# A transformer stack on eight cores: layer norm at once or a chunk later, and ELU on ScalarE or VectorE

## The edit

In attention A, ELU + 1 is computed as exp(-relu(-x)) + max(x, 0) in place of exp(min(x, 0)) + max(x, 0): the first operation moves from VectorE to ScalarE and reads PSUM there. The copies of V (`vbuf`) and of the context (`cch`) out of PSUM move from VectorE to ScalarE. In all three places with a deferred layer norm, `emit_ln` is issued straight behind its own chunk's epilogue. In attention B's projection, the residual tile `x3f` is one buffer in place of two, and from the third output tile the matmuls wait for everything that VectorE was given so far, in place of the tile two before.

```diff
@@ -315,7 +315,7 @@
                             self.wt(16)
                             e_k = st.inc(T.matmul(ppk[half][:, :], self.ones_r16[:, 0:128],
                                                   wka_b[:, hs], start=False, stop=True))
-                            self.w(T, sv, v_free[half])
+                            self.w(T, ss, v_free[half])
                             for kt in range(NT):
                                 self.wt(8 + kt)
                                 T.matmul(ppv[half][:, :], self.xnt[kt][:, sl], wva[kt][:, hs],
...
@@ -323,26 +323,27 @@
                             self.wt(17)
                             e_v = st.inc(T.matmul(ppv[half][:, :], self.ones_r16[:, 0:128],
                                                   wva_b[:, hs], start=False, stop=True))
-                            self.w(V, st, e_k)
+                            self.w(Sc, st, e_k)
+                            self.w(Sc, sv, te_free[ei])
+                            Sc.activation(tm[ei][:, :], ppk[half][:, :], AF.Relu, scale=-1.0)
+                            Sc.drain()
+                            tm_free[ei] = ss.inc(Sc.activation(tm[ei][:, :], tm[ei][:, :],
+                                                               AF.Exp, scale=-1.0))
                             self.w(V, ss, tm_free[ei])
                             self.w(V, st, kbuf_cons)
-                            self.w(V, sv, te_free[ei])
                             V.drain()
-                            e_m = sv.inc(V.tensor_single_scalar(tm[ei][:, :], ppk[half][:, :],
-                                                                0.0, ALU.min))
-                            self.w(Sc, sv, e_m)
-                            tm_free[ei] = ss.inc(Sc.activation(tm[ei][:, :], tm[ei][:, :], AF.Exp))
-                            self.w(V, ss, tm_free[ei])
                             k_free[half] = sv.inc(V.scalar_tensor_tensor(
                                 kbuf[tt][:, hs], ppk[half][:, :], 0.0, tm[ei][:, :],
                                 op0=ALU.max, op1=ALU.add))
                             te_free[ei] = k_free[half]
                             ei ^= 1
-                            self.w(V, st, e_v)
-                            self.w(V, st, kbuf_cons)
-                            v_free[half] = sv.inc(V.tensor_copy(vbuf[tt][:, hs], ppv[half][:, :]))
+                            self.w(Sc, st, e_v)
+                            self.w(Sc, st, kbuf_cons)
+                            v_free[half] = ss.inc(Sc.activation(vbuf[tt][:, hs],
+                                                                ppv[half][:, :], AF.Copy))
                     e_tiles = sv.n
                     self.w(T, sv, e_tiles)
+                    self.w(T, ss, ss.n)
                     for dt in range(NT):
                         for eh in range(2):
                             b = (dt * 2 + eh) % 2
...
@@ -440,19 +439,18 @@
                         e_q = st.inc(T.matmul(
                             ppa[b][:, :], wqa_b[:, ot * 128:ot * 128 + 128],
                             self.ones512[:, :], start=False, stop=True))
-                        if ot == 1 and pend_ln[0] is not None:
-                            pend_ln[0]()
-                            pend_ln[0] = None
-                        self.w(V, st, e_q)
+                        self.w(Sc, st, e_q)
+                        self.w(Sc, sv, te_free1[ei])
+                        Sc.activation(tm[ei][:, :], ppa[b][:, :], AF.Relu, scale=-1.0)
+                        Sc.drain()
+                        e_e = ss.inc(Sc.activation(tm[ei][:, :], tm[ei][:, :],
+                                                   AF.Exp, scale=-1.0))
+                        self.w(V, ss, e_e)
                         V.drain()
-                        e_m = sv.inc(V.tensor_single_scalar(tm[ei][:, :], ppa[b][:, :],
-                                                            0.0, ALU.min))
-                        self.w(Sc, sv, e_m)
-                        e_e = ss.inc(Sc.activation(tm[ei][:, :], tm[ei][:, :], AF.Exp))
-                        self.w(V, ss, e_e)
                         qfree[b] = sv.inc(
                             V.scalar_tensor_tensor(qch[ot][:, :], ppa[b][:, :], 0.0,
                                                    tm[ei][:, :], op0=ALU.max, op1=ALU.add))
+                        te_free1[ei] = qfree[b]
                         ei ^= 1
                     e_qdone = sv.n
                     self.w(T, sv, e_qdone)
...
@@ -468,15 +466,15 @@
                     e_z = sv.inc(V.tensor_copy(r_z16[:, :], r_z[:, :]))
                     for et in range(NT):
                         b = et % 2
-                        self.w(T, sv, cfree[b])
+                        self.w(T, ss, cfree[b])
                         for dt in range(NT):
                             ins = T.matmul(ppb[b][:, :], KV16[dt][:, et * 128:et * 128 + 128],
                                            qch[dt][:, :], start=(dt == 0), stop=(dt == NT - 1))
                         e_c = st.inc(ins)
-                        self.w(V, st, e_c)
-                        cfree[b] = sv.inc(V.tensor_copy(cch[et][:, :], ppb[b][:, :]))
-                    e_cdone = sv.n
-                    self.w(T, sv, e_cdone)
+                        self.w(Sc, st, e_c)
+                        cfree[b] = ss.inc(Sc.activation(cch[et][:, :], ppb[b][:, :], AF.Copy))
+                    e_cdone = ss.n
+                    self.w(T, ss, e_cdone)
                     self.w(T, sv, e_z)
                     e_zb = st.inc(T.matmul(pzb[:, :], self.ones_rf[:, :], r_rz[:, :],
                                            start=True, stop=True))
...
@@ -511,21 +507,11 @@
                     self.lq_on(self.sr,
                                self.scr1[:, cols].rearrange("(t p) s -> p t s", p=128),
                                x1f[:, :].rearrange("p (t s) -> p t s", s=512))
-
-                    def mk_ln(cc0, eep):
-                        def go():
-                            self.w(V, sv, eep)
-                            self.w(Sc, sv, eep)
-                            e_ln = self.emit_ln(x1f, xb, xsq, self.xnt, cc0,
-                                                pstats, ppt[0], ppt[1])
-                            ep_evt[NT - 2] = max(ep_evt[NT - 2], e_ln)
-                            ep_evt[NT - 1] = max(ep_evt[NT - 1], e_ln)
-                            ln_evt[0] = e_ln
-                            ln_ss[0] = self.ss.n
-                        return go
-                    pend_ln[0] = mk_ln(c0, e_ep)
-                if pend_ln[0] is not None:
-                    pend_ln[0]()
+                    self.w(V, sv, e_ep)
+                    self.w(Sc, sv, e_ep)
+                    e_ln = self.emit_ln(x1f, xb, xsq, self.xnt, c0, pstats, ppt[0], ppt[1])
+                    ep_evt[NT - 2] = e_ln
+                    ep_evt[NT - 1] = e_ln
                 self.barrier()
 
     def ffn(self, src_dram, dst_dram, do_ln, tag):
...
@@ -592,9 +575,6 @@
                         self.w(Q, sv, e_ep_prev)
                         e_x = self.load_chunk_f32(xf, src_dram, ch * 512)
                     self.w(T, self.shh[gi], e_hb)
-                    if g == 0 and pend_ln[0] is not None:
-                        pend_ln[0]()
-                        pend_ln[0] = None
                     for ot in (3, 4, 5, 6, 7, 0, 1, 2):
                         if g == 0:
                             self.w(T, sv, pyo_free[ot])
...
@@ -625,19 +603,11 @@
                            dst_dram[:, cols].rearrange("(t p) s -> p t s", p=128),
                            x2f[:, :].rearrange("p (t s) -> p t s", s=512))
                 if do_ln:
-                    def mk_ln(cc0, eep):
-                        def go():
-                            self.w(V, sv, eep)
-                            self.w(Sc, sv, eep)
-                            e_ln = self.emit_ln(x2f, xb, xsq, self.xnt, cc0,
-                                                pyo[0], pyo[1], pyo[2])
-                            pyo_free[0] = pyo_free[1] = pyo_free[2] = e_ln
-                            ln_evt[0] = e_ln
-                            ln_ss[0] = self.ss.n
-                        return go
-                    pend_ln[0] = mk_ln(ch * 512, e_ep)
-            if pend_ln[0] is not None:
-                pend_ln[0]()
+                    self.w(V, sv, e_ep)
+                    self.w(Sc, sv, e_ep)
+                    e_ln = self.emit_ln(x2f, xb, xsq, self.xnt, ch * 512,
+                                        pyo[0], pyo[1], pyo[2])
+                    pyo_free[0] = pyo_free[1] = pyo_free[2] = e_ln
         self.barrier()
 
     def attn_b(self):
...
@@ -977,54 +941,36 @@
                 self.w(T, sv, ybn_evt[b])
                 for ot in range(NT):
                     pb_ = ot % 2
-                    self.w(T, sv, ep_ot[ot - 2] if ot >= 2 else pr_free[ot])
+                    self.w(T, sv, sv.n if ot > 1 else 0)
```

(36 more changed lines are left out.)

## What the kernel has to compute

```python
def _L0_attn_a_ref(x, Wq, bq, Wk, bk, Wv, bv, Wo, bo):   # linear attention
    Q = jax.nn.elu(x @ Wq.T + bq) + 1.0
    K = jax.nn.elu(x @ Wk.T + bk) + 1.0
    V = x @ Wv.T + bv
    KV = jnp.einsum('bnd,bne->bde', K, V)
    Z = jnp.einsum('bnd,bd->bn', Q, K.sum(axis=1) + 1e-06)
    context = jnp.einsum('bnd,bde->bne', Q, KV) / Z[..., None]
    return context @ Wo.T + bo
...
x = x + attn_a(_layernorm(x))
x = x + ffn(_layernorm(x))       # 1024 -> 4096, gelu, -> 1024
x = x + attn_b(_layernorm(x))    # causal softmax attention, 16 heads of 64, rope, then y @ Wproj
x = x + ffn(_layernorm(x))       # the same weights again
```

## The kernel as it stood

| What | Value |
|---|---|
| Time, median of 2 runs | 6561.92 us |
| The profiled execution: time / span of its slowest core (7) | 6559.77 us / 6558.4 us |
| Spans of the 8 cores | 6518.5 to 6558.4 us |
| TensorE busy, share of the span | 4795.1 us, 73% |
| ScalarE busy, share | 1821.3 us, 28% |
| VectorE busy, share | 1539.3 us, 23% |
| Attention A, K and V half (255 to 660 us): TensorE, VectorE, ScalarE busy | 399.22, 170.71, 40.41 us |
| Attention A, Q half (698 to 1436 us): the same | 530.00, 372.80, 78.66 us |
| FFN 1, second matrix (1996 to 2697 us): the same | 505.21, 160.78, 40.38 us |
| Attention B, projection (5023 to 5450 us): the same | 220.50, 186.46, 38.90 us |

### Its profile

How to read it: one execution, slowest core, us unless ns; L and a number is a source line. 1 busy time by engine, 2 the same in 40 slices (tenths; PEclk the granted TensorE clock), 3 DMA queues, 4 the chain that set the end, 5 groups by cost and what they waited for, 6 DMA issues and landing times.

```text
span 6558.4 us, 56619 instructions; the slowest of 8 cores (6518.5 to 6558.4 us)
## 1 busy us (share of the span) xinstructions
PE 4795.1 (73%) x19408; PEld 1771.9 (27%) x19408; DVE 1539.3 (23%) x2478; ACT 1821.3 (28%) x2414; POOL 81.7 (1%) x158
## 2 busy tenths in 40 slices
PE   3599677749987777576686687776775555997887
PEld 0133222214433322231122122122221112443333
DVE  4444444530001122123202112112112441000000
ACT  2000011003330000003665665665763002331000
POOL 0000000000010000000000000000000000001000
PEclk6799778869998888796877877877877667998998
DMA  3200311032234232200000000000002224226333
GB/s 90 39 1 1 64 52 52 26 79 80 75 95 120 92 103 93 60 0 4 4 6 5 5 6 5 5 6 5 5 6 77 92 90 96 76 76 154 112 103 116
DMA packets 259271, 356.27 MB, mean 54 GB/s; under 512 B 20341, under 2 KB 168053, under 8 KB 256694
## 3 DMA queue, kind: packets, MB, share of 16 engines
q1 hardware_dynamic: 237462, 304.53, 14.4%
q0 software_dynamic: 21536, 48.12, 4.4%
HBM read 257.96 MB, written 142.74 MB: 61 GB/s over the span
## 4 chain that ended last, share of the span: by engine, by line
PE 60%; DVE 13%; ACT 10%; DMA 9%; issue 5%; DVEq 2%; ACTq 1%; POOL 1%; SPq 0%; another core or an unknown queue 0%; POOLq 0%
ACT expb L892 7%; PE f2pyo L604 7%; PE f1pyo L604 6%; PE f2pph L551 6%; PE f1pph L551 6%; PE py L856 4%; PE psc L873 4%; PE py L860 3%; DVE xnt L235 2%; PE ppt L491 2%; PE ppk L313 2%; PE pr L983 2%; PE p L713 2%; PE ppv L321 2%; PE pkv L351 2%
## 5 line engine op out<-in xcount | busy, mean ns | idle before, releaser
L892 ACT ACTIVATE expb<-psc 128x1024 bf16<-128x1024 f32 x896 | 891.0, 1023 | 187.8 <-PE psc L880 175.8
L856 PE MATMUL py<-expb,vpair 128*65 128x512 bf16 (+3 forms) x1152 | 471.5, 409 | 297.4 <-ACT expb L892 278.0
L604 PE MATMUL f2pyo<-f2hb,f2w 128*128 128x512 bf16 x2048 | 463.7, 390 | 131.1 <-DMA f2hb<-scr_h 112.2
L604 PE MATMUL f1pyo<-f1hb,f1w 128*128 128x512 bf16 x2048 | 469.6, 393 | 49.7 <-DVE xnt L235 23.2
L551 PE MATMUL f1pph<-xnt,f1w 128*128 128x512 bf16 x2048 | 449.5, 381 | 66.4 <-DMA f1w<-w 61.0
L551 PE MATMUL f2pph<-xnt,f2w 128*128 128x512 bf16 x2048 | 449.5, 381 | 61.2 <-DMA f2w<-w 56.3
L873 PE MATMUL psc<-xnt,kpair 64*128 64x512 bf16 (+3 forms) x1152 | 473.3, 411 | 7.6 <-DVE vpair L810 7.5
L880 PE MATMUL psc<-xnt,kpair 64*128 64x512 bf16 (+3 forms) x1152 | 473.9, 411 | 0.0
L860 PE MATMUL py<-expb,vpair 128*65 128x512 bf16 (+3 forms) x1152 | 471.8, 410 | 0.0
L833 DVE CAST ybuf<-py 64x512 bf16<-64x512 f32 x64 | 43.7, 683 | 1501.2 <-PE py L860 1452.5
L895 ACT ACTIVATE expb<-psc 128x512 bf16<-128x512 f32 (+3 forms) x256 | 112.1, 438 | 846.7 <-PE psc L885 844.7
(11 more groups left out here) (198 smaller groups left out, 4754.3 us busy)
## 6 DMA issues: line engine op xcount, KB each, us to landing
p_xf<-xT SPq DMA_DIRECT2D x16, 2048.0 KB, 15.9
scr_h<-f1hs SPq DMA_DIRECT2D x256, 128.0 KB
f1hb<-scr_h SPq DMA_DIRECT2D x64, 512.0 KB, 9.1
scr_h<-f2hs SPq DMA_DIRECT2D x256, 128.0 KB
f2hb<-scr_h SPq DMA_DIRECT2D x64, 512.0 KB, 9.0
scr<-p_x1f SPq DMA_DIRECT2D x8, 2048.0 KB, 9.6
f1xf<-scr SPq DMA_DIRECT2D x8, 2048.0 KB, 14.5
scr<-f1x2f SPq DMA_DIRECT2D x8, 2048.0 KB, 7.9
```

What stands on the lines that cost most here:

```text
L604: ins = T.matmul(pyo[ot][:, :], w2s[jt][:, ot * 128:ot * 128 + 128], hb[gi][:, jj * 512:jj * 512 + 512], start=(jt == 0), stop=(jt == NJ - 1))
L856: T.matmul(py0[0:65, pcol0:512], vpair[:, pt * 130:pt * 130 + 65], expb[pbank][:, pcol0:512], start=(pt == 0), stop=(pt == plast))
L892: exp_free[bank] = ss.inc(Sc.activation(expb[bank][:, :], psc[bank][:, :], AF.Exp, scale=0.125))
```

## A guess before measuring

TensorE was taken to set the pace inside every changed stage, except at borders between 512-column chunks, where a chain through VectorE's normalisation does. Terms: -42 - 20 - 2 + 5 = -59 us, giving 6502 us, range 6465 to 6560.

## On the chip

Faster: a run takes 1.1% less time than it did.

The changed kernel takes 0.9888 of the time before (95% interval 0.9869 to 0.9906), which is 73.5 us less (62 to 86 us) of 6564.65 us, the median of the ten runs of the kernel before that were taken with it. The fastest runs are 6480.8 us after and 6557.3 us before. In many executions of every kernel here the cores of one die (cores 0 to 3 or 4 to 7) or of both had a lower clock and took some per cent more; the ratios leave them out, and the experiments, most of which have too few others for a ratio, are compared by the stages of undisturbed traces.

What follows compares the result with a forecast made beforehand.

Steps and rivals of the forecast that it cites:

- FFN 1, forecast -42 us: FFN 1, second half, seven borders: statistics wait only for the square (3.62 us), chain about 6 us earlier each, -42 us.
- K and V half, forecast -2 us: Attention A, K/V half: TensorE is never waited for by a tile, -2 us.
- Attention A, Q half, forecast -20 us: Attention A, second half: short qch waits go, cch copies leave the reciprocal's queue; about 2.5 us a chunk, -20 us.
- the earlier statistics and the query tile that is then missing cancel: Attention A, second half: undeferred statistics start some 1.5 us earlier, one query tile fewer is done; no net effect.
- the short waits between query tiles go: Attention A, second half: ScalarE does relu and exp, VectorE one operation, so waits for qch (0.21 us and more) go.
- Attention B, projection, forecast +5 us: Attention B, projection: layer norm fills the 12.55 us drecb wait, but normalisation (9.8 us) and tile waits cost; +5 us.
- My own sum: Attention B, projection: a chunk takes 55.5 instead of 57.5 us if the clock rises, some 65 at the lower level.
- the six new gaps of a chunk: Attention B, projection: each output tile from the third waits for VectorE's 0.69 us and handshake, about 1 us, six times.
- The strongest way to the other side: Projection gaps hold TensorE at the lower clock (+56 us), relu and exp delay ScalarE, query tiles gain nothing; 6575 us.

## Afterwards

### Why the prediction was right

I forecast 6502 us, -59 us in all, and a ratio of 0.9888 (-73.5 us) was measured. Of the 15 us by which I was short, 12 are attention B's projection, whose sign I had wrong. The main cause is the layer norm's place in FFN 1's second matrix: before, it stood in TensorE's order behind the wait for the next chunk's first hidden block, which SyncE issues behind the epilogue's store and which takes 9 to 10.5 us to land. With that order alone changed, the seven chunks of that stage went from 636.8 to 594.1 us and the kernel's mean span from 6535.9 to 6494.2. With the order left and only the load issued earlier, the chunks went to 597.6 us. With the whole change they take 594.7.

Point by point, by the stages' measured differences (means over six cores). "The ScalarE part" is the move of relu, exp and the copies of V and of the context to ScalarE; "borders" are those between 512-column chunks, at which VectorE adds the residual ("the adds") and then normalises.

- **FFN 1, forecast -42 us, measured -42.1.** The argument was that only the square (3.62 us) stays in front of the statistics. The trace after shows them 3.77 us behind the square's start, and 76.1 us of idle time in front of them, all ended by ScalarE's square, where 113.9 us had been ended by the load.
- **K and V half, forecast -2 us, measured -1.8.** This is hardly clear of what traces differ by: the kernels in which this half is as before reach the Q half after 670.7 to 672.1 us, those with the ScalarE part after 669.6 to 670.5. My argument was that TensorE waits there only for the last tile of a group, and the rows agree: K^T V's matmuls waited 4.9 us for VectorE's copy of V before, and 2.8 us for ScalarE's after.
- **Attention A, Q half, forecast -20 us, measured -19.7.** The sum came out by luck, since two steps under it are wrong and their errors cancel. I said that the earlier statistics and the query tile that is then missing cancel. Alone, the earlier layer norm cost 5.8 us (763.6 against 757.8). Beside the ScalarE part it cost 23.6 us (738.1 against 714.5). And I said that the short waits between query tiles go: from the fourth tile to the denominator the kernel needs 15.58 us with min on VectorE and 15.64 us with relu on ScalarE. The ScalarE part alone is worth 43.3 us (714.5 against 757.8), and it gains them elsewhere. First, at the border: before, the tile waiting when the normalisation ends still needed min, exp and the last operation one after the other on two engines, and the first query tile's exp stood in front of the square; on ScalarE, relu and exp are done while VectorE normalises, and the next tile starts 4.1 us earlier (seven borders, 29 us). Second, the context's copies no longer stand behind VectorE's reciprocal of 3.34 us: the 7.9 us that matmuls waited for them go, and the context matmuls' busy time falls from 118.9 to 111.9 us. These sizes come from one border and from the slowest core of each trace, and no run moved the copies alone, so how the 43.3 us divide is argued and not shown.
- **Why the two parts do not add.** With relu and exp on ScalarE, a query tile that is computed ahead of the layer norm is finished in its shade. The next query tile starts 32.19 us behind the adds whether the layer norm is moved or not; deferred, it is the fourth tile, moved, the third. The denominator's matmuls come 2.34 us later for it (50.17 against 47.83 us behind the adds), 16 us for seven borders. The rest goes with TensorE's clock: behind the same idle time of 2.43 us the denominator's matmuls ran at 409 ns each with the layer norm deferred and at 568 ns with it moved, 16.8 and 25.3 us in all; on the eight cores these are 15.1 to 17.8 and 23.8 to 25.5 us. With min on VectorE the deferral had a price of its own: the layer norm ended 33.9 us behind the start of the adds, and 32.2 with the layer norm moved. That paid for most of the missing tile.
- **Attention B, projection, forecast +5 us, measured -7.1.** This step failed. My own sum was 55.5 us a chunk in place of 57.5; I then raised it because the six new gaps of a chunk, in front of each output tile from the third, might keep TensorE at its lower level. They did not: a tile's eight matmuls took 1.89 us between gaps of 1.08 us, which is the 2.4 GHz level. The sum by chunk held: from the first chunk's residual store to the eighth's the changed kernel takes 385.2 us and the kernel before 399.6, 2.1 us less a chunk. What I left out is the first chunk, which has no layer norm of a chunk ahead to gain from and pays the six waits all the same: its store comes 49.9 us behind the stage's first wait for `drecb`, in place of 42.4, and so half of the gain is lost. The waits themselves are real. With the changed kernel's tiles waiting for the tile two before, as before the change, the stage took 406.5 us in place of 467.8. So all else that the change does in the projection is worth 68 us, mainly because statistics and broadcasts now run while `drecb` is being loaded (TensorE waited 99.2 us in all for it before, 24.0 in that run), and the waits for everything given to VectorE gave 61 of them back.

The groups of the kernel after that show the ScalarE part, by line: first the denominator's matmuls, then VectorE's one operation, exp and relu:

```profile
L458 PE MATMUL p_pstats<-qch,ksumT 128*1 128x512 bf16 x64 | 25.3, 568 | 19.4 <-DVE qch L451 19.4
...
L451 DVE SCALAR_TENSOR_TENSOR qch<-ppa,tm 128x512 bf16<-128x512 f32 x64 | 44.2, 691 | 137.5 <-ACT tm L446 136.2
...
L446 ACT ACTIVATE tm<-tm 128x512 f32<-128x512 f32 x64 | 40.3, 630 | 4.6 <-issue 0.3
...
L444 ACT ACTIVATE tm<-ppa 128x512 f32<-128x512 f32 x64 | 38.2, 597 | 227.4 <-PE ppa L439 210.8 <-DVE qch L451 16.6
```

Relu out of PSUM takes 597 ns on ScalarE; min out of PSUM took 691 ns on VectorE. The Trainium skill, page "ScalarE: Activation LUTs", section "Rules for kernel authors", says to put relu, max and min on VectorE, which is faster by element in bf16 from a single source. For this float32 tile in PSUM the measurement decides the other way. The rate is the small part of it: 0.09 us on each of the Q half's 64 query tiles, and as much on each of its 64 copies of the context (597 ns against 685), can be 12 of the 43.3 us at most, so the larger part must come from when each engine is free. The same page, section "Table sets: the hidden batching unit", says that cheap functions such as relu lie in every table set. So relu and exp should take turns without a load, and the trace agrees: exp starts 0.67 us behind the start of a relu of 0.60 us (872.86 and 873.53 us).

The strongest way to the other side that I named needed a low clock in the projection and a ScalarE too slow for the query tiles. Neither came true: the tiles behind the new gaps ran at 2.4 GHz, and the ScalarE part alone made the Q half 43.3 us shorter.

### What to carry to other kernels

Deferred work stands in an engine's order behind whatever was issued ahead of it: look at what ends the idle time in front of it, and if that is a load which another queue issues late, either move the work up or issue the load earlier; both gave about 40 us here. Let a matmul group wait for the release of its own PSUM buffer and not for the newest event of the engine that empties it: of two buffers that wait made one, at 1.24 us a tile, 61 us in attention B's projection. The Trainium skill, page "Perfetto Trace Analysis", section "Matmuls", says that groups should rotate through PSUM banks so that emptying one overlaps the next group's matmuls; the runs agree, since rotating and waiting for the bank's own release took 406.5 us, and rotating but waiting for the newest event 467.8. Two changes that use the same slack are to be measured alone and together: here, in attention A's Q half, +5.8 us (the layer norm moved) and -43.3 us (the ScalarE part) made -19.7.

### What the runs showed of the hardware

- TensorE's granted clock did not follow the idle time in front of a group alone: after the same 2.43 us, the denominator's eight matmuls, each with a weight of one column, took 3.21 us with the layer norm moved and 1.89 us with it deferred (both with the ScalarE part). I had not put that into any term, and in the Q half it is worth 8.5 us. The Trainium skill, page "TensorE: Matmul & The Clock Gate", part "The HAM clock gate", says that the gate watches TensorE's activity on a clock of its own that does not start with the work, so that the same work can meet a change of level at another place. These traces fit that and do not prove it.
- Pieces of 1.89 us of work with gaps of 1.08 us kept the 2.4 GHz level in the projection. Behind the long waits it was not there at once: in the kernel before, 8 query matmuls behind 8.31 us of idle time took 3.32 us, and the next 8 took 1.90 us.
- Cores of one execution differ by 42 us (6443.0 to 6485.4 us in the kernel after), though all do the same work; for small terms the stage table therefore uses means over cores and not the slowest core.
